# A sorted expert layer's entry: three batches normed inside the last attention turn, output banks of their own, and a first tile gathered by one-hot matmuls

### Which function is being tuned?

```python
def _L2_ffn_ref(hidden_states, Wr, br, Wg, Wu, Wd):          # 4 experts, one per row
    logits = x @ Wr + br
    probs = jax.nn.softmax(logits, axis=-1)
    top_w, top_idx = jax.lax.top_k(probs, 1)
    g = jnp.einsum('td,edf->tef', x, Wg)                     # 256 -> 1024
    u = jnp.einsum('td,edf->tef', x, Wu)
    y = jnp.einsum('tef,efd->ted', jax.nn.silu(g) * u, Wd)
    return jnp.take_along_axis(y, top_idx[:, :, None], axis=1)[:, 0] * top_w
...
    x = x + _L2_xattn_ref(_layernorm(x), ctx_2048, ...)      # 16 heads of 128, 4 key heads
    x = x + _L2_ffn_ref(_layernorm(x), Wr, br, Wg, Wu, Wd)
    x = x + _L3_xattn_ref(_layernorm(x), ctx_2048, ...)      # 32 heads of 8
    x = x + _L3_ffn_ref(_layernorm(x), w_gate, w_up, w_down) # activations quantised per row
```

### What does the change do?

Rows 0 to 5 of the eight row tiles (batches 0 to 2) have no update left in the last attention turn. Their statistics, power, normalisation (on ScalarE, as scale and shift) and transposes are placed inside that turn, at fixed steps. The last turn's outputs use banks of their own, and TensorE no longer waits for the reciprocal or for the first addition between them. The sorted layer starts with the last two row tiles only; the logits of the first six are issued ahead of them. The first sorted tile is no longer read back from DRAM: a one-hot matrix made on VectorE by comparing slots with 0 to 127 multiplies the normed rows in 16 matmuls. The scatter and the load of the other tiles stay. In the fourth attention the queries' blocks are interleaved with a key block; in the last feed-forward the gate and up product of tile n+2 is issued before the transposes of tile n, its activation before the copies of tile n, and the last two rows' quantisation comes after the scale of tile 2.

```diff
+        LAST_SUM, LAST_Y = 5, [(7, 6), (7, (NS - 3) % 3)]
...
+                    if last_turn(g) and c == TILE_END[0]:
+                        top_power(g_, 0, 0, DONE)
...
+                    if last_turn(g):
+                        top_early_scalar(act, c)
...
+                elif last_turn(g):
+                    v.wait_ge(x_upd, (g * TB + k) * 2 + (X_AT[4] + 1))
...
+                    if last_turn(g):
+                        top_rows(v, c)
 
             l2_turns(v, turn, dve_steps)
-            inverse(TURNS - 1, 1)
+            v.wait_ge(x_upd, X_AT[5] - TB)
+            v.bn_stats(stats[:, DONE, :], x[:, DONE, :])
+            inverse(TURNS - 1, 1, LAST_SUM)
             for half in range(2):
-                add_out(TURNS - 1, 1, half)
+                add_out(TURNS - 1, 1, half, LAST_Y[1][half])
...
+                if at == LAST_SUM:
+                    pe.wait_ge(xT_cp, TOP_CP + DONE // TB)
...
+                    mm = pe.matmul(bank(at, 1, h), l2_acc[k][:, h * P:(h + 1) * P], ones[:, 0:1], start=True, stop=True)
...
+                at = LAST_Y[k][half] if last_turn(g) else 7
                 if half == 0:
...
-                    pe.wait_ge(l2_inv, g * TB + (k + 1))
+                    if k == 1 and last_turn(g):
+                        pe.wait_ge(x_upd, X_AT[5] - 3)
+                    else:
+                        pe.wait_ge(l2_inv, g * TB + (k + 1))
+                elif at == XT_BANK[1]:
+                    pe.wait_ge(xT_cp, TOP_CP + 2)
+                elif at != 7:
+                    pe.wait_ge(l2_e, TURNS * (2 * NS))
...
+                    mm = pe.matmul(bank(at, D, i * D), l2_oT[k][:, h * P:(h + 1) * P],
...
+                    if last_turn(g) and c in XT_AT:
+                        top_turn(pe, XT_AT[c])
...
-            sums(TURNS - 1, 1)
+            sums(TURNS - 1, 1, LAST_SUM)
...
+        s_one = sb("s_one", [P, NT, P], F32, top)
...
-        SX = [(0, 2), (2, TILES2)]
+        SX = [(1, 2), (2, TILES2)]
+        DONE = NT - TB
+        XN_AT, XT_AT, XT_COPY_AT = {17: 0, 18: 1, 19: 2, 20: 3, 22: 4, 23: 5}, {19: 0, 22: 1, 24: 2}, {21: 0, 24: 1, 26: 2}
+        XT_BANK, LOGIT_BANK = (5, 6, 5, 6), 0
+        SHIFTED, LOGITS, INCLUSIVE, PLACED, HOT, EXPERTS = 1, 2, 3, 4, 5, 7
+        TOP_K, TOP_PS, TOP_CP = norm_count["k"], norm_count["ps"], norm_count["cp"]
+        norm_count.update(k=TOP_K + 2, ps=TOP_PS + B, cp=TOP_CP + B)
+
+        def last_turn(g):
+            return isinstance(g, int) and g == TURNS - 1
+
+        def top_rows(v, c):
+            rows = slice(0, DONE)
+            if c == 3:
+                v.wait_ge(x_upd, X_AT[4] + 2 * TB * KH * (B - 1))
+            if 3 <= c < 3 + DONE:
+                ins = v.bn_stats(stats[:, c - 3, :], x[:, c - 3, :])
+                if c == 2 + DONE:
+                    dve_steps.then(v, ins)
+            if c == 3 + DONE:
+                for n in range(DONE):
+                    ins = v.bn_aggr(mv[:, n, :], stats[:, n, :])
+                dve_steps.then(v, ins)
+            if c == 4 + DONE:
+                v.tensor_scalar(veps[:, rows], mv[:, rows, 1], LN_EPS, None, ALU.add).then_inc(ln_veps, 1)
+                dve_steps.then(v, v.tensor_tensor(t_nb[:, rows], mv[:, rows, 0], half_power[:, rows], ALU.mult))
+            if c == TILE_END[0] + 2:
+                v.wait_ge(ln_rstd, TOP_K + 1)
+                dve_steps.then(v, v.tensor_tensor(t_nb[:, rows], t_nb[:, rows], rstd[:, rows], ALU.mult))
+                v.tensor_tensor(t_nb[:, rows], t_nb[:, rows], t_nb[:, rows], ALU.add).then_inc(s_routed, 1)
+
+        def top_last_rows(v):
+            rows = range(DONE, NT)
+            v.wait_ge(x_upd, X_AT[5])
+            dve_steps.then(v, v.bn_stats(stats[:, NT - 1, :], x[:, NT - 1, :]))
+            for n in rows:
+                ins = v.bn_aggr(mv[:, n, :], stats[:, n, :])
+            dve_steps.then(v, ins)
+            v.tensor_scalar(veps[:, DONE:NT], mv[:, DONE:NT, 1], LN_EPS, None, ALU.add).then_inc(ln_veps, 1)
+            v.wait_ge(ln_rstd, TOP_K + 2)
+            for n in rows:
+                v.tensor_scalar(s_xn[:, n, :], x[:, n, :], mv[:, n, 0:1], rstd[:, n:n + 1], ALU.subtract, ALU.mult)\
+                    .then_inc(xn_done, 2)
+
+        def top_power(g, part, first, end):
+            g.wait_ge(ln_veps, TOP_K + part + 1)
+            g.tensor_tensor(rstd[:, first:end], veps[:, first:end], half_power[:, first:end], ALU.pow).then_inc(ln_rstd, 1)
+
+        def top_early_scalar(act, c):
+            if c in XN_AT:
+                n = XN_AT[c]
+                act.wait_ge(s_routed, SHIFTED)
+                act.activation(s_xn[:, n, :], x[:, n, :], ACT.Identity, bias=t_nb[:, n:n + 1], scale=rstd[:, n:n + 1])\
+                    .then_inc(xn_done, 2)
+            if c in XT_COPY_AT:
+                top_turned(act, XT_COPY_AT[c])
+
+        def top_turned(act, r):
+            act.wait_ge(xT_ps, TOP_PS + r + 1)
+            act.activation(xT[:, :, r * S:(r + 1) * S], bank(XT_BANK[r]).rearrange("p (c s) -> p c s", c=DC), ACT.Copy)\
+                .then_inc(xT_cp, 1)
+
+        def top_turn(pe, r):
+            if r < 2:
+                pe.wait_ge(l2_far, TURNS * NM)
+            elif r == 2:
+                pe.wait_ge(xT_cp, TOP_CP + 1)
+            else:
+                pe.wait_ge(x_upd, X_AT[5])
+            pe.wait_ge(xn_done, NT * TOP_K + 2 * (r + 1) * TB)
+            for c in range(DC):
+                for k in range(TB):
+                    mm = pe.transpose(bank(XT_BANK[r], P, c * S + k * P), s_xn[:, r * TB + k, c * P:(c + 1) * P], ident[:, :])
+            mm.then_inc(xT_ps, 1)
...
-            sp.wait_ge(x_upd, X_AT[5])
             sp.dma_start(s_rw[:, :, :], t["L2_router"]).then_inc(s_pland, 16)
             sp.dma_start(s_rb[:, :], t["L2_rbias"].to_broadcast([P, E2])).then_inc(s_pland, 16)
+            sp.wait_ge(x_upd, X_AT[5])
...
 
         def top_pool(g):
-            g.wait_ge(s_routed, 3)
+            top_power(g, 1, DONE, NT)
+            g.wait_ge(s_routed, PLACED)
...
-                g.indirect_dma_start(s_in[:, :], bass.IndirectOffsetOnAxis(s_pos[:, n:n + 1], 0), xn[:, n, :], None)\
+                g.indirect_dma_start(s_in[:, :], bass.IndirectOffsetOnAxis(s_pos[:, n:n + 1], 0), s_xn[:, n, :], None)\
                     .then_inc(s_scat, 16)
...
-            act.preload_act_table(ACT.Exp)
-            act.wait_ge(s_routed, 1)
+            top_turned(act, B - 1)
+            act.wait_ge(s_routed, LOGITS)
             act.activation(s_a[:, :, :], s_log[:, :, :], ACT.Exp).then_inc(s_exp, 1)
             act.preload_act_table(ACT.Silu)
...
-            v.wait_ge(x_upd, X_AT[5])
-            norm_vector(v, ln_top, x)
+            top_last_rows(v)
 
...
             v.tensor_copy(s_pos[:, :], s_posf[:, :]).then_inc(s_routed, 1)
+            for a in range(0, NT, NT // 2):
+                z = a + NT // 2
+                v.tensor_tensor(s_one[:, a:z, :], s_iota[:, :].unsqueeze(1).to_broadcast([P, NT // 2, P]),
+                                s_posf[:, a:z].unsqueeze(2).to_broadcast([P, NT // 2, P]), ALU.is_equal).then_inc(s_routed, 1)
...
+                    if (i, a) == (0, 1):
+                        turned(1)
                     v.wait_ge(ff_gd, 2 * i + a + 1)
                     cols = slice(a * HF, (a + 1) * HF)
                     v.tensor_tensor(s_h[i % 2][:, cols], bank(2 + a), s_g[i % 2][:, cols], ALU.mult).then_inc(s_hd, 1)
...
             turned(0)
-            turned(1)
             product(0)
             for i in range(TILES2):
                 if i + 1 < TILES2:
...
-            pe.wait_ge(x_upd, X_AT[5])
-            norm_tensor(pe, ln_top)
-            pe.wait_ge(xT_cp, ln_top["cp_end"])
+            def logits(first, end):
+                for n in range(first, end):
+                    for c in range(DC):
+                        mm = pe.matmul(bank(LOGIT_BANK, E2, n * E2), xT[:, c, n * P:(n + 1) * P], s_rw[:, c, :],
+                                       start=(c == 0), stop=(c == DC - 1))
+                return mm
+
+            pe.wait_ge(xT_cp, TOP_CP + DONE // TB)
             pe.wait_ge(s_pland, 64)
-            for n in range(NT):
-                for c in range(DC):
-                    mm = pe.matmul(bank(7, E2, n * E2), xT[:, c, n * P:(n + 1) * P], s_rw[:, c, :], start=(c == 0), stop=(c == DC - 1))
-            mm.then_inc(s_routing, 1)
-            pe.wait_ge(s_routed, 2)
+            pe.wait_ge(l2_e, TURNS * (2 * NS))
+            logits(0, DONE)
+            top_turn(pe, B - 1)
+            pe.wait_ge(xT_cp, TOP_CP + B)
+            logits(DONE, NT).then_inc(s_routing, 1)
+            pe.wait_ge(s_routed, INCLUSIVE)
...
-            pe.wait_ge(s_routed, 4)
-            chosen = [bass.ds(pe.value_load(s_eid[0:1, i:i + 1], min_val=0, max_val=E2 - 1), 1) for i in range(TILES2)]
+            chosen = []
+
+            def choose(first, end):
+                for i in range(first, end):
```

(129 more changed lines are left out.)

2 lines of the change are left out of this document (1 added, 1 removed).

### Where does the old version spend its time?

How to read it: one execution, slowest core, us unless ns; L and a number is a source line. 1 busy time by engine, 2 the same in 40 slices (tenths; PEclk the granted TensorE clock), 3 DMA queues, 4 the chain that set the end, 5 groups by cost and what they waited for, 6 DMA issues and landing times.

```text
span 2578.1 us, 53602 instructions
## 1 busy us (share of the span) xinstructions
PE 2429.3 (94%) x19492; PEld 1714.3 (66%) x19554; DVE 1721.9 (67%) x3352; ACT 1481.5 (57%) x3286; POOL 1376.6 (53%) x935
## 2 busy tenths in 40 slices
PE   7999999969999999999999999999869899999997
PEld 5677777747777777777777777777646544444434
DVE  5455757657877878778787787878611367566546
ACT  2244444435555665566655666556411478888897
POOL 1045645425766766667666676666510368777500
PEclk9989999989999999999999999999879999999999
DMA  5122222320001000010000100001310200100100
GB/s 191 55 93 86 86 81 74 112 77 17 1 17 47 18 17 2 17 47 17 17 1 17 47 17 17 1 17 43 150 47 11 64 19 18 30 15 23 54 4 18
DMA packets 42484, 108.81 MB, mean 42 GB/s; under 512 B 5060, under 2 KB 26056, under 8 KB 37064
## 3 DMA queue, kind: packets, MB, share of 16 engines
q1 hardware_dynamic: 40440, 102.41, 11.7%
q0 software_dynamic: 768, 2.10, 0.3%
q10 hardware_dynamic: 1008, 0.79, 0.1%
HBM read 99.91 MB, written 4.98 MB: 41 GB/s over the span
## 4 chain that ended last, share of the span: by engine, by line
PE 78%; DVE 9%; ACT 6%; issue 5%; POOL 1%; DMA 1%; another core or an unknown queue 0%; SPq 0%; DVEq 0%; ACTq 0%; POOLq 0%
PE psum L1673 9%; PE psum L546 6%; PE psum L548 6%; PE psum L547 6%; PE psum L2611 4%; PE psum L1654 4%; PE psum L1584 4%; PE psum L1602 4%; PE psum L1599 4%; PE psum L1600 4%; PE psum L2578 3%; ACT l_p L2414 3%; PE psum L1980 3%; PE psum L2544 3%; PE psum L426 2%
## 5 line engine op out<-in xcount | busy, mean ns | idle before, releaser
L1313 POOL TENSOR_TENSOR xn<-xn,l_p 128x512 f32<-128x512 f32 (+1 forms) x400 | 634.4, 1586 | 178.8 <-ACT l_p L1355 162.3
L1441 DVE TENSOR_TENSOR l_plo<-l_p,l_phi 128x512 fp32r<-128x512 f32 (+1 forms) x464 | 405.9, 876 | 63.2 <-ACT l_p L1355 42.2
L2414 ACT ACTIVATE l_p<-psum 128x1024 f32<-128x1024 f32 x416 | 398.0, 1037 | 57.4 <-PE psum L2578 52.7
L1354 ACT ACTIVATE l_phi<-psum 128x512 fp32r<-128x512 f32 (+1 forms) x464 | 279.4, 602 | 222.1 <-PE psum L548 142.6
L1490 DVE TENSOR_REDUCE l_mx<-psum 128x1 f32<-128x512 f32 (+2 forms) x512 | 305.9, 617 | 38.5 <-PE psum L1654 38.0
L1355 ACT ACTIVATE l_p<-psum 128x512 f32<-128x512 f32 (+1 forms) x464 | 281.4, 606 | 0.0
L2389 POOL TENSOR_TENSOR l_rs<-l_ms,half_power 128x32 f32<-128x32 f32 x45 | 244.2, 5430 | 68.5 <-DVE l_ms L2439 58.5
L2611 PE MATMUL psum<-l_p,l_vs 64*32 64x256 f32 x6656 | 251.9, 378 | 5.7 <-POOL l_vs L2385 3.1
L1584 PE MATMUL psum<-l_m,l_ones 128*128 128x512 f32 (+1 forms) x464 | 233.1, 502 | 0.0
L1673 PE MATMUL psum<-l_w,l_ctx 128*128 128x256 f32 (+1 forms) x832 | 217.0, 383 | 9.2 <-ACT l_qa L1372 5.4
L1654 PE MATMUL psum<-l_kThi,l_qThi 128*128 128x512 f32 (+2 forms) x512 | 200.5, 430 | 4.5 <-DVE l_mx L1490 1.7
(11 more groups left out here) (397 smaller groups left out, 5186.5 us busy)
## 6 DMA issues: line engine op xcount, KB each, us to landing
w_stage<-in_L_w_dram SPq DMA_DIRECT2D x76, 384.0 KB, 3.0
l_w<-in_L_w_qkv_dram SPq DMA_DIRECT2D x16, 1024.0 KB, 4.8
l_ct<-in_ctx_tiles_dram SPq DMA_DIRECT2D x52, 128.0 KB, 2.1
c_T<-in_ctx_T_dram SPq DMA_DIRECT2D x4, 1601.0 KB, 7.8
l_ctx<-in_ctx_T_dram SPq DMA_DIRECT2D x4, 1601.0 KB, 6.8
c_N<-in_ctx_dram SPq DMA_DIRECT2D x4, 1536.0 KB
s_wg<-in_L_gate_dram SPq DMA_DIRECT2D x4, 1024.0 KB, 11.8
s_wu<-in_L_up_dram SPq DMA_DIRECT2D x4, 1024.0 KB, 14.0
```

Source lines behind the costliest of these rows:

```text
L1313: g_.tensor_tensor(l2_acc[k][0:r, :], first[0:r, :], l2_p[c % 3][0:r, :], ALU.add)\
L1441: v.tensor_tensor(l2_plo[c % 3][0:r, :], l2_p[c % 3][0:r, :], l2_phi[c % 3][0:r, :].bitcast(F32), ALU.subtract)\
L2414: act.activation(l3_p[ring(odd, c)][:, :], psum[:, (c % 2) * 2 * BANK:(c % 2 + 1) * 2 * BANK], ACT.Exp, scale=float(D3) ** -0.5).then_inc( ...
```

### How fast was the old version?

| | |
|---|---|
| median of three runs | 2577.42 us |
| profiled execution | 2579.81 us, span 2578.1 us |
| TensorE busy | 2429.3 us, 94% |
| VectorE busy | 1721.9 us, 67% |
| ScalarE busy | 1481.5 us, 57% |
| GpSimd busy | 1376.6 us, 53% |
| chain that ended last | PE 78%, DVE 9%, ACT 6%, issue 5% |

### Faster or slower?

The edit saved 0.93% of the run time.

The changed kernel takes 2552.4 us (median of four runs, 2549.41 to 2556.41) where the kernel before took 2576.8 beside it (2573.41 to 2579.41): a ratio of 0.9907, 95% interval 0.9888 to 0.9926, 24.4 us less. Its profiled execution took 2549.41 us, span 2547.5.

The account below looks back on a forecast made before the run. The prediction took the kernel to be bound by latency where the change acts. Its terms, 1.8 + 9.8 + 8.5 - 2.5 + 4.5, summed to 22.1 us less, so 2555.5 us, range 2549 to 2565.

Parts of the forecast that it names:

- the last outputs: End of the last attention turn: with own banks the two outputs follow each other, about 1.8 us less.
- the first sorted tile: From scatter to first gate product: one-hot matmuls replace the first tile's scatter and reload, 8.5 us less net.
- the fourth attention: Interleaved order of keys and queries there: claimed to give nothing.
- the last layer: Last feed-forward: gate products issued ahead and 2.8 us of last rows moved behind the third tile's scale, 4.5 us less.
- Norm to logits: From statistics to router logits: only the last rows' work, about 6.1 us, stays behind the last row; 9.8 us less.
- Price in the last turn: Last attention turn: twelve transposes on busy TensorE and a power on GpSimd added, 2.5 us more.
- The feared way to a slower kernel: Last attention turn: extra rows stall in-order engines at every step, over 25 us, giving 2584 us; slower had chance 0.02.

### Why was the prediction right in the whole, and where its terms missed?

The forecast was 22.1 us less, 2555.5 us; the kernel became 24.4 us faster, 2552.4 us. That the whole came so close is in part luck. By the traces, cut at the same instructions, the gain was 24.15 us: the last outputs gave 2.3 us more than forecast, the first sorted tile 1.5, the last attention turn cost 1.3 less, the fourth attention gave 0.6 that nobody forecast, and the last layer gave 3.6 less. (2577.4 less 22.1 is 2555.3; the forecast's 2555.5 is off by 0.2, which changes nothing.)

**The main cause is two pieces of latency taken out of the sorted layer's entry**, where TensorE had nothing else to do. Cut at the same instructions, the traces show 15.9 us between the last addition to x and the router's logits before, and 6.2 after; 34.3 us between the slots of the sorted list and the first down product before, and 24.3 after. Together that is 19.7 of the 24.15 us. Each was tested by itself. With the first tile read back from DRAM again, the kernel took 2563.3 us, and the second stretch went back to 33.9. With the first six row tiles normed behind the last attention turn instead of within it, by the same instructions, it took 2563.6 us, and the first stretch became 19.4.

**Norm to logits: forecast 9.8 us less, measured 9.8.** The mechanism was right: only the last rows' work is left behind the last addition. That the size was right to the tenth is luck, since its parts were off in both directions: the power on GpSimd (variance to the inverse root) for two columns took 0.71 us where the 1.65 of eight columns was assumed, and the eight last logit matmuls took 1.87 us where 1.3 was assumed (the granted clock was 0.53 over the 10 us around them), and 0.4 us of aggregation and epsilon were not listed.

**First sorted tile: forecast 8.5 us less, measured 10.0.** Its mechanism was right: the scatter and the reload of the first tile left the path. The forecast's own parts do not give its 8.5: a first gate product 8.6 us earlier, less 1.2 for turn and copy of tile 1, is 7.4. Measured, the 32 matmul instructions of the gather took 5.5 us (6 assumed) and the first gate product started 7.0 us behind the slots (8 assumed) instead of 16.6, which is 9.5 us earlier. The first tile's product then met a clock back at its upper level, which the forecast did not price: its first four matmuls took 1.98 us, and 3.62 before. That paid for the 1.7 us between the end of this product and the start of the next, with the wait for tile 1, its turn and its copy; from one product's start to the next passed 8.8 us, and 9.3 before. One us of this term goes with the clock: in four traces with the gather the first gate product started 6.8 to 8.0 us behind the slots, and the stretch took 23.9 to 25.1 us.

The Trainium skill ("TensorE: Matmul & The Clock Gate", section "Wait — 56ns, not 53.3ns?") gives 426.7 ns for the start-to-start of 512 columns cold and 215.7 ns warm. The trace agrees in proportion: from one group of four gate matmuls to the next passed 3.42 us at the lower level, 0.86 us each (1895.61 to 1899.03 us before the change), and 1.72 us at the upper, 0.43 each, so each is twice the page's figure. What was removed is latency rather than bytes: before the change the last of eight scatters, issued 1.26 us apart, needed 2.40 us to land, and the reload 2.83. The Trainium skill ("DMA: Bandwidth & Descriptors", section "Anatomy of one DMA — SWDGE (gpsimd) path") gives a DMA issued by GpSimd a fixed cost of about 2.0 us whatever its size, and the scatter's 2.40 us lie near it.

**Last outputs: forecast 1.8 us less, measured 4.1.** With one bank for all, the last turn's sum and its output groups waited for VectorE to read the bank; with banks of their own the outputs follow each other. That was right, and mis-sized in two places. The forecast counted from the last sum on and left out that this sum itself waited for an addition in the same bank: from the last value product to the sum passed 2.56 us before, 1.19 after. And it had no term for the clock: the second output group took 2.07 us at a granted clock of 0.50, against 1.10 of the first at 0.92. With own banks both groups took 1.97 us together at 1.00. With all of them put back into one bank the kernel took 2557.6 us in a single run, and the path from the last value product to the logits 18.1 us instead of 11.4.

**Price in the last turn: forecast 2.5 us, measured 1.2.** The twelve transposes took 1.8 us of TensorE by the trace's rows; the turn returned to 50.94 us, its length before the change, when all the work on the six row tiles was moved out of it.

**Last layer: forecast 4.5 us less, measured 0.9. This is the term that failed.** It took moving 3 us of row work (the norm and quantisation of the last two row tiles) on VectorE to behind the third tile's scale, and issuing gate products ahead, for a gain from the start. But VectorE is what bounds the first three tiles: before the change it was busy 9.4 and 9.5 us of the layer's first two 10 us (third of the five busy columns):

```profile
2534.00:2544.00 10.00, 6.54 (x37) 3.33 (x35) 9.41 (x25) 6.98 (x10) 0.70 (x1) 1.00 0.00 0
2544.00:2554.00 10.00, 7.40 (x50) 5.09 (x52) 9.51 (x25) 6.26 (x10) 0.00 (x0) 1.00 0.08 26
```

Timeline of VectorE in the changed kernel, around the moved rows:

```profile
2516.27 0.20 DVE L2903 TENSOR_SCALAR f_hd<-f_hs,f_ws 128x1 f32<-128x1 f32 x1
2516.51 0.73 DVE L2799 TENSOR_SCALAR xn<-x,mv,rstd 128x256 f32<-128x256 f32 x2
...
2519.53 1.29 DVE L2894 TENSOR_TENSOR f_h<-psum,f_g 128x512 f32<-128x512 f32 x2
```

And TensorE at the same time:

```profile
2517.09 1.03 PE L2988 MATMUL psum<-l_v,f_hT 128*128 128x256 bf16 x8 [0.48 <-ACT f_hT L2947]
2520.74 2.83 PE L2960 MATMUL psum<-l_v,l_qT 128*128 128x512 bf16 x7 [2.62 <-DVE f_h L2894]
```

VectorE goes from one operation to the next without a gap, and TensorE waits 2.62 us for it; the seven recorded instructions of the product then take 2.83 us, where seven take 1.67 at a granted clock of 1.00, which was 0.66 from 2520.36 to 2524.36 us. The first row tile was added 2.6 us earlier than before the change, the third 0.8 us later; then 0.5 us came back with each of the next three tiles and 0.1 with each of the last two. With the row work put back ahead of the loop over the tiles, in a single run, the layer took 40.6 us against 40.5: its place is worth nothing. In one trace (that of the kernel with one bank for the last outputs) the same last layer kept its clock and took 39.2 us, so the fallen clock costs 1.3 us of a gain that would else be 2.2; before the change the clock stayed at 1.00 through the layer. Those 2.2 us belong to the earlier gate products and to one short VectorE operation less in each tile's scale (0.19 us a tile); the two were not tried apart.

The feared way to a slower kernel, a last turn stalled at each step by the extra rows, did not happen: TensorE was busy 18.0 of 18 us there (1820 to 1838 us). The 0.6 us that went between the first down product and the last layer, with the fourth attention in it (620.7 us before, 620.1 after), are less than the spread of that stretch in five traces of the same order, 618.4 to 620.1 us, so whether the interleaved queries gain anything stays open; it was not tried alone.

### What carries over to other kernels?

Where a layer begins with a norm over all rows, look for rows whose last update is already behind, and do their share inside the stage before: work that makes the path 13.3 us longer behind that stage cost 1.2 us within it. A data-dependent reorder through DRAM can be bridged by making only its first tile on chip, if that tile's product is as long as the rest of the trip. Before moving work on an engine to free another, check whether the engine has any gap there: without one the order changes nothing.

### What was not expected of the hardware?

A wait of TensorE can cost twice: once as idle time and once as matmuls at a granted clock of 0.50. Four gate matmuls took 3.62 us behind 16.5 us of idle time and 1.98 behind the gather; 24 logit matmuls took 5.1 to 5.3 us in the two kernels with more waits ahead of them and 2.74 in the changed one. It need not: behind a wait of some 2.5 us in the last layer the clock fell in four traces and stayed at 1.00 in a fifth. Also, the unchanged first 1790 us of the program moved by up to 6.4 us between traces, more than all but two of the terms above, so single spans can't judge such terms; stretches between the same instructions could.
